# A DLRM interaction kernel: 64 more field pairs computed in batch rows, sums dealt anew over three engines, half-width last layers

## The chip, the cores and the metric

One core of a Trainium2 chip. The time is the device time of one execution in microseconds (us), median of the runs shown. The engines are named as in the profile: PE (TensorE matmul; PEld is its weight load), DVE (VectorE), ACT (ScalarE), POOL (GpSimd), SP (SyncE, which only issues DMAs here).

## What is computed

2048 examples look up one 64-element row in each of 40 tables. For each of the 780 field pairs (i, j) the interaction is `z = sum((e_i @ W_ij) * e_j)` with a 64x64 matrix of its own; then come three dense layers.

```
e = stack([tbl_f[ids[:, f]] for f in range(40)], axis=1)     # 2048 x 40 x 64
z[b, p] = sum_e((e[b, i_p] @ W[p]) * e[b, j_p])              # 780 pairs
h = relu(concat([z, dense_ctx]) @ W_top1 + b_top1)           # 796 -> 512
y = relu(h @ W_top2 + b_top2) @ W_top3                       # 512 -> 256 -> 1
```

Everything is float32.

## The kernel before

**Tiles.** The batch is cut into 4 groups of 512 rows. Fields are taken in 20 neighbours k (fields 2k and 2k+1 of `ORDER`). For each group the gathered rows of a neighbour pair are transposed on PE into `V` (128 = two fields x 64, 512 batch columns); the copy out of PSUM is ACT's in group 0 (L693) and DVE's in the others (L784).

**Units.** 780 *units* of 4 pairs each, 195 per group, are listed in `GROUP_UNITS`, and PE and DVE go through them in that order. There are two kinds.

- *Column units* ("a", and "d" for the diagonal): 131 per group. PE forms W applied to two left fields (16 matmuls, L897) in one of three PSUM slots `Ups`; DVE multiplies by `V` of the right fields into `P` (L813); PE then adds the 64 rows of each product with a selector matrix into `Zps` (L917). One such reduction, a *quad*, serves two units, so a group has 66 of them. `Zps` is filled in three parts per group (`PART_ENDS`), each copied to `z` by ACT.
- *Row units* ("b"): 64 per group, 16 left neighbours times 4 tiles of 128 batch rows. Batch rows lie on the partitions (16 matmuls, L890), DVE multiplies by the gathered rows of the last 8 fields in their natural layout, `VN` (L801) into one of three slots `PB`, and the 64 elements of each of 16 products are summed along the row. Who sums is fixed by the unit's number: ACT with 16 accumulating copies (L685), DVE with one reduce (L770), or POOL with six halving adds (L640, L641). In groups 1 to 3 every sixth unit is POOL's and the rest ACT's; in group 0 (`ramp_units`) 53 are ACT's and 11 DVE's. The sums land in `zB`, which PE transposes once a group (*ztr*, L927).

**The dense layers** of group g run on PE amid the units of group g+1: four steps of layer 1 (L939, 14 matmuls of 512 columns), two of layer 2 (L946) and one of layer 3, one step in every `MLP_APART` = 10 units. Each takes an `Ups` slot until ACT has applied bias and relu (L725, L727). Group 3's layers run alone at the end.

**Gathers.** POOL issues 8 indirect DMAs per neighbour pair and group (L665), in order, at places that a planner (`schedule`) works out from assumed costs; `SPACE_US` is its spacing per group. Four staging slots, and two copies of `V` for the first 16 neighbours, let them run ahead of the units.

**The start.** The first four neighbour pairs of group 0 are not gathered: SP loads their eight small tables whole (250 KB each, L562), DVE builds one-hot matrices (L759) and PE multiplies (L861).

**What waits for what.** PE may fill an `Ups` slot when DVE (or, for a dense step or ztr, ACT) has emptied it; DVE may write a `PB` slot when its sum is done:

```
pe.wait_ge(mul_done, x + 1)                      # slot last used by a unit
pe.wait_ge(mlp_out, g * MLP_STEPS + x + 1)       # slot last used by a dense step
...
if i >= 0 and on_act(i):                         # i: the row unit three earlier
    dve.wait_ge(sums_act, act_sums(i + 1))
...
steps += [(B_AT[i] + 1.5 + 0.2 * j, ("sum", i, j)) for i in range(len(B_AT)) if on_act(i) for j in range(4 * JP)]
steps += [(mlp_at(g, m) + 0.00001, ("mlp", g, m)) for g in range(GROUPS) for m in range(MLP_STEPS)]
```

The last two lines are of `act_order`: ACT's queue is written out in the order of the units' numbers, so a sum behind a dense step's relu waits with it.

SP also loads the weights `wf` in 336 pieces (L608) and the exchanged copies for the "d" units (L577).

Of the kernel before, what the change touches and what calls it, by code (L numbers as in the profile page):

```python
# [37 lines left out]
RAMP_TO, A_LAST = 10, 8  # L38


def ramp_units(a_items, b_items):
# [21 lines left out]
    while a < len(a_items) or i < len(b_items):  # L63
        if i < len(b_items) and a >= a0 + apart * (i - i0) and b_items[i][1] >= a_items[a][1]:
            out.append((b_items[i], i % 6 != 5))
            i += 1
        else:
            out.append((a_items[a], False))
# [4 lines left out]
def group_units(g):  # L73
# [3 lines left out]
    a_items = [item for k in reversed(range(PAIRS)) for item in row_items(k) if item[0] != "b"]  # L77
# [118 lines left out]
MLP_STEPS = N1 // P128 + N2 // P128 + 1  # L196
# [5 lines left out]
def w_layout(g):  # L202
# [3 lines left out]
    for unit in GROUP_UNITS[g]:  # L206
        item = unit[:2] if unit[0] == "b" else unit
# [810 lines left out]
```

## Time and profile before

| | us |
|---|---|
| median of 3 runs (1155.07 to 1156.13) | 1155.1 |
| the profiled execution's own time | 1155.85 |
| its span, first to last instruction | 1153.8 |
| busy PE / DVE / ACT / POOL | 1128.9 / 980.4 / 867.0 / 695.6 |
| start to first unit | 45.2 |
| units of groups 0, 1, 2, 3 | 251.3, 276.0, 274.1, 268.5 |
| from the last unit to the end | 38.8 |

Busy time is the union of an engine's instructions; a share near 100% may still hide short pauses. The four group times come from counting the unit's matmuls: unit 0 starts at 45.2, unit 35 at 91.2, unit 195 at 296.5, unit 275 at 430.2, unit 390 at 572.5, unit 585 at 846.6 and the last, 779, at 1115.1.

### The profile page before, as it was taken

To read this page: it belongs to the slowest core of one execution; us is meant where nothing else is said; L and a number is where in the kernel's file an instruction comes from. 1 tells how busy PE (TensorE), PEld (TensorE's weight loads), DVE (VectorE), ACT (ScalarE), POOL (GpSimd) and SP (SyncE) were. 2 spreads that over 40 slices of the span, in tenths; PEclk is the share of its full clock that TensorE was granted. 3 is DMA by queue.
4 is the path that set the end of the run, shared out by engine and by line. 5 is a ranking of instruction groups with operands and counts; after the bars stand their busy time and mean duration, and the time that the engine had idled before them with its cause. 6 is when DMAs were issued, how large, how long until landed. Compare 5 with 4: busy or idle time off the path is not lost.

```text
span 1153.8 us, 46094 instructions
## 1 busy us (share of the span) xinstructions
PE 1128.9 (98%) x17504; PEld 412.1 (36%) x17504; DVE 980.4 (85%) x899; ACT 867.0 (75%) x6885; POOL 695.6 (60%) x834
## 2 busy tenths in 40 slices
PE   6999999999999999999999999999999999999998
PEld 2333333333333333333333333333333333333333
DVE  8599999999775889999975779999986678999960
ACT  1488899889275879989556678999935678999951
POOL 7765566555667667777667656776666666641200
PEclk9999999999999999999999999999999999999999
DMA  6434233333323223333432223323242322322110
GB/s 174 126 91 104 69 93 88 74 79 81 101 70 80 74 60 92 92 86 75 113 90 62 68 66 88 89 64 98 70 118 60 82 67 67 89 76 77 54 32 0
DMA packets 77066, 93.40 MB, mean 81 GB/s; under 512 B 17008, under 2 KB 60800, under 8 KB 76716
## 3 DMA queue, kind: packets, MB, share of 16 engines
q1 hardware_dynamic: 57360, 70.50, 21.1%
q0 software_dynamic: 19456, 19.96, 9.1%
q8 instruction: 140, 2.29, 0.8%
q14 instruction: 78, 0.64, 0.2%
q10 hardware_dynamic: 32, 0.01, 0.0%
HBM read 79.91 MB, written 0.01 MB: 69 GB/s over the span
## 4 chain that ended last, share of the span: by engine, by line
PE 81%; DVE 8%; issue 5%; ACT 4%; DMA 1%; SPq 1%; DVEq 0%
PE Ups L897 33%; PE Zps L917 17%; PE Ups L890 15%; PE Ups L939 9%; DVE P L813 4%; ACT PB L685 3%; PE Ups L876 3%; PE Ups L861 3%; PE Ups L946 2%; DVE PB L801 2%; DMA P<-V 1%; DMA V<-tbl 1%; DVE zB L770 1%; SPq L577 0%; PE Ups L927 0%
## 5 line engine op out<-in xcount | busy, mean ns | idle before, releaser
L685 ACT ACTIVATE PB<-PB 128x64 f32<-128x64 f32 x3408 | 815.5, 242 | 95.4 <-DVE PB L801 92.2
L813 DVE TENSOR_TENSOR P<-Ups,V 128x1024 f32<-128x1024 f32 x504 | 598.5, 1215 | 91.1 <-PE Ups L897 88.5
L665 POOL DMA_INDIRECT stage<-tbl,idx x512 | 486.2, 950 | 276.5 <-PE Ups L897 96.5
L685 ACT ACTIVATION_READ_ACCUMULATOR PB<-PB 128x1 f32 x3408 | 641.4, 188 | 0.0
L897 PE MATMUL Ups<-V,wf 64*32 64x512 f32 x8384 | 535.2, 591 | 7.2 <-DVE P L813 2.9
L801 DVE TENSOR_TENSOR PB<-Ups,VN 128x1024 f32<-128x1024 f32 x256 | 311.6, 1217 | 22.4 <-PE Ups L890 19.9
L917 PE MATMUL Zps<-P,sel 64*32 64x512 f32 x4192 | 282.4, 590 | 0.0
L890 PE MATMUL Ups<-wf,V 64*32 64x512 f32 x4096 | 275.5, 590 | 1.8 <-DVE P L813 1.2
L897 PEld LDWEIGHTS Ups<-V,wf 64*32 64x32 f32 x8384 | 152.6, 106 | 286.4 <-issue 164.4
L640 POOL TENSOR_TENSOR PB<-PB 128x512 f32<-128x512 f32 (+4 forms) x160 | 97.5, 609 | 69.4 <-DVE PB L801 58.6
L917 PEld LDWEIGHTS Zps<-P,sel 64*32 64x32 f32 x4192 | 80.9, 107 | 138.7 <-issue 134.2
L890 PEld LDWEIGHTS Ups<-wf,V 64*32 64x32 f32 x4096 | 77.3, 107 | 137.9 <-issue 95.6
L665 POOL DMA_INDIRECT VN<-tbl,idx x96 | 90.6, 944 | 51.3 <-PE Ups L897 23.5
L939 PE MATMUL Ups<-z,w1s 128*128 128x512 f32 x224 | 99.6, 598 | 2.0 <-DVE P L813 1.3
L725 ACT ACTIVATE h<-Ups,b1s 128x512 f32<-128x512 f32 x16 | 11.0, 687 | 83.7 <-PE Ups L939 83.7
L939 PEld LDWEIGHTS Ups<-z,w1s 128*128 128x128 f32 x224 | 41.5, 190 | 58.7 <-issue 48.4
L784 DVE COPY V<-Ups 128x512 f32<-128x512 f32 x60 | 40.8, 681 | 17.6 <-PE Ups L876 17.3
L876 PEld LDWEIGHTS Ups<-ident,stage 128*128 128x128 f32 x256 | 27.3, 140 | 50.2 <-DVE P L813 28.3
L876 PE MATMUL Ups<-ident,stage 128*128 128x128 f32 x256 | 41.4, 285 | 0.3 <-DVE P L813 0.3
L861 PE MATMUL Ups<-P,V 125*64 125x512 f32 x128 | 31.1, 644 | 10.4 <-DVE P L759 10.4
L693 ACT COPY V<-Ups 128x512 f32<-128x512 f32 x20 | 11.4, 574 | 39.1 <-PE Ups L861 37.6
L946 PE MATMUL Ups<-h,w2s 128*128 128x512 f32 x64 | 29.2, 602 | 0.0
(36 smaller groups left out, 167.8 us busy)
## 6 DMA issues: line engine op xcount, KB each, us to landing
wf<-w_units SPq DMA_DIRECT2D x336, 160.0 KB
P<-V SPq DMA_DIRECT2D x80, 128.0 KB
stage<-tbl,idx POOLq DMA_INDIRECT x512
V<-tbl SPq DMA_DIRECT2D x8, 250.0 KB
w1s<-w SPq DMA_DIRECT2D x1, 1792.0 KB, 9.6
VN<-tbl,idx POOLq DMA_INDIRECT x96
w2s<-w SPq DMA_DIRECT2D x1, 512.0 KB, 9.4
idx<-ids SPq DMA_DIRECT2D x1, 240.0 KB, 14.8
```

What stands on the lines that cost most here:

```text
L640: pool.tensor_tensor(p[:, :, :e], p[:, :, :e], p[:, :, e:2 * e], ALU.add).then_inc(halved, 1)
L665: pool.indirect_dma_start(out=natural_rows(m, t)[:, D * f:D * f + D], out_offset=None, in_=tables[field][:, :], in_offset=bass.IndirectOff ...
L685: last = act.activation(p, p, ACT.Copy, accum_out=zB[:, t, at:at + 1])
L801: dve.tensor_tensor(PB[:, B_INDEX[n] % PB_SLOTS, :, :], Ups[:, slot, :, :], v, ALU.mult).then_inc(mul_done, 1)
L813: dve.tensor_tensor(p, Ups[:, slot, :, :rows], v, ALU.mult).then_inc(mul_done, 1)
L861: last = pe.matmul(Ups[D * f:D * f + D, slot, 0, :], V[:HOT_ROWS, j + f, D * c:D * c + D], hot(n)[:, f, :], start=c == 0, stop=c == HOT_TI ...
L876: last = pe.transpose(Ups[:, slot, 0, P128 * t:P128 * (t + 1)], natural_rows(m, t), ident[:, :])
L890: last = pe.matmul(Ups[out, slot, b, :], V[rows, v_slot(g, k), r0:r0 + 32], wf[rows, c % W_SLOTS, at:at + WB_COLS], start=True, stop=True)
L897: last = pe.matmul(Ups[out, slot, bank, :size], wf[rows, c % W_SLOTS, at + 32 * strip:at + 32 * strip + 32], V[rows, v_slot(g, pair), :siz ...
L917: last = pe.matmul(Zps[out, h, :size], sel[rows, 31 - to:63 - to], P[rows, a % P_SLOTS, strip % 2, :size], start=at == 0, stop=strip_ends( ...
L939: last = pe.matmul(Ups[:, slot, 0, :size], w1s[:, k % ZT, P128 * x:P128 * (x + 1)], z[:, k, :size], start=n == 0, stop=n == ZT - 1)
L946: last = pe.matmul(Ups[:, slot, 0, :size], w2s[:, k, P128 * (x - 4):P128 * (x - 3)], h1[:, k, :size], start=k == 0, stop=k == 3)
```

## The change

- 16 column units per group (those that pair the left neighbours 0 to 3 with 12 to 15) become 16 row units "c": left neighbours 15, 14, 13, 12 in four tiles, against the first 8 fields, whose gathered rows are now kept in `VL`, one copy for all groups. A group has 115 column units, 80 row units and 58 quads; the number of units stays 195. `Zps` is filled in two parts, and the step that folded part 0 (ACT L704, DVE L823) goes. The c sums and the dense features, now loaded beside them, take a seventh `z` tile of 80 rows and a second, smaller ztr per group.
- Sums are dealt by `SUM_TURN`: of 20 row units 15 go to ACT, 3 to DVE and 2 to POOL; in the later part of group 0 by `RAMP_TURN`, of 8 units 5, 2 and 1.
- In groups 1 to 3 one row unit follows every 1.32 column units (before: 1.86). In group 0 row units may run up to three left neighbours ahead.
- Layers 1 and 2 are cut in halves of 256 columns: 8 and 4 steps, layer 1 in 10 units' distance and layer 2 in 14.
- Each small table of the start is loaded in two pieces (rows 0 to 111 and 112 to 124); one table of each pair is issued by ACT, the other by SP.
- Gathers are spaced by 1.5 us in all groups. Those of the kept rows wait until the previous group's units are multiplied. The descriptor scratch of POOL's DMAs is set to 8192.

```diff
+LATE = 4
+C_KEYS = (15, 14, 13, 12)
-    out += [("a", k, jp) for jp in range(last - 1, k, -1)]
+    out += [("a", k, jp) for jp in range(last - 1, k, -1) if not (k < LATE and jp in C_KEYS)]
-RAMP_TO, A_LAST = 10, 8
+RAMP_TO, A_LAST, AHEAD, RAMP_TURN = 10, 2, 3, "AADAADAP"
+def ready(item, k):
+    return k <= (AHEAD if item[0] == "c" else item[1] + AHEAD)
...
-            out.append((b_items[i], i % 6 != 5))
+            out.append((b_items[i], RAMP_TURN[(i - i0) % len(RAMP_TURN)]))
...
+    b_items += [("c", k, t) for k in C_KEYS for t in range(TILES[g])]
-        while i < len(b_items) and a >= 3 + 1.86 * i:
+        while i < len(b_items) and a >= 3 + 1.32 * i:
...
-PART_ENDS = (QUADS - 2 * PART, QUADS - PART, QUADS)
+PART_ENDS = (QUADS - PART, QUADS)
...
+SUM_TURN = "AAADAAPAAADAAAPADAAA"
+def sums_by(i):
+    return RAMP_SUMS[i] if i < len(RAMP_SUMS) else SUM_TURN[(i - len(RAMP_SUMS)) % len(SUM_TURN)]
...
-MLP_STEPS = N1 // P128 + N2 // P128 + 1
+HALF = GB // 2
+L1_STEPS, L2_STEPS = 2 * N1 // P128, 2 * N2 // P128
+MLP_STEPS = L1_STEPS + L2_STEPS + 1
...
-MLP_APART = 10
+MLP_APART, LAST_APART = 10, 14
...
+def ztr_at(g, x):
+    return min(B_AT[b_end(g, x) - 1] + 7.2, TOTAL - 0.7)
...
-SPACE_US = (1.5, 1.6, 1.7, 1.8)
+SPACE_US = (1.5, 1.5, 1.5, 1.5)
...
+        VL = sb("VL", [P128, GB // P128, WB_COLS])
-        zB = sb("zB", [P128, GB // P128, B_PAIRS])
-        z = sb("z", [P128, ZT + 1, GB])
+        zB = sb("zB", [P128, GB // P128, B_PAIRS + C_ROWS])
+        z = sb("z", [P128, ZT, GB])
...
+        def hot_table(eng, r, f):
+            j = 2 * (JP - 1 - r) + f
+            table = tables[ORDER[2 * J0 + j]].rearrange("(p k) e -> p (k e)", k=HOT_TILES)
+            for rows in (slice(0, HOT_CUT), slice(HOT_CUT, HOT_ROWS)):
+                eng.dma_start(V[rows, HOT_TABLES + j, :], table[rows, :]).then_inc(hot_loaded[r], 16)
...
-                for f in range(2):
-                    sp.dma_start(V[:HOT_ROWS, HOT_TABLES + j + f, :],
...
+                hot_table(sp, r, 1)
...
+                if r == PAIRS - LATE and g:
+                    pool.wait_ge(mul_done, U0[g])
...
         def _(act):
+            for r in range(JP):
+                hot_table(act, r, 0)
...
-                    v = VN[:, g % 2, unit[2]:unit[2] + 1, :].to_broadcast([P128, 2, WB_COLS])
+                    v = VN[:, g % 2, unit[2]:unit[2] + 1, :] if unit[0] == "b" else VL[:, unit[2]:unit[2] + 1, :]
+                    v = v.to_broadcast([P128, 2, WB_COLS])
...
-                if n in Z0_BEFORE:
...
-                    dve.tensor_tensor(z0, Zps[:, 1, :SIZES[g]], z0, ALU.add).then_inc(z0_done, 1)
...
-                        last = pe.matmul(Ups[:, slot, 0, :size], w1s[:, k % ZT, P128 * x:P128 * (x + 1)], z[:, k, :size],
+                        last = pe.matmul(Ups[:, slot, 0, :HALF], w1s[:rows, k, P128 * m:P128 * (m + 1)],
+                                         z[:rows, k, cols], start=n == 0, stop=n == ZT - 1)
...
-    nc = bacc.Bacc("TRN2", target_bir_lowering=False, num_devices=1)
+    nc = bacc.Bacc("TRN2", target_bir_lowering=False, num_devices=1, dynamic_dma_scratch_size=8192)
```

## Rows read from the trace of the kernel before

**Rows 1.** The page's first part: busy time, share of the span, instructions.
```profile
PE 1128.9 (98%) x17504; PEld 412.1 (36%) x17504; DVE 980.4 (85%) x899; ACT 867.0 (75%) x6885; POOL 695.6 (60%) x834
```

**Rows 2.** Busy time of each engine by stage (window, length, engines, clock, DMA).
```profile
0.00:45.20 45.20, 34.21 (x152) 12.61 (x153) 30.67 (x44) 6.58 (x11) 33.67 (x39) 1.00 0.62 176
...
91.20:296.50 205.30, 200.31 (x3496) 70.91 (x3504) 197.86 (x176) 177.96 (x1437) 121.59 (x129) 1.00 0.34 87
296.50:430.20 133.70, 132.91 (x1842) 48.54 (x1834) 99.27 (x91) 85.45 (x669) 92.06 (x112) 1.00 0.30 75
430.20:572.50 142.30, 142.10 (x2524) 51.50 (x2516) 139.37 (x127) 126.94 (x1040) 103.01 (x127) 1.00 0.34 88
572.50:846.60 274.10, 273.26 (x4348) 100.79 (x4340) 236.92 (x217) 212.15 (x1707) 187.31 (x230) 1.00 0.32 81
846.60:1115.10 268.50, 266.46 (x4295) 98.62 (x4287) 231.75 (x208) 215.55 (x1739) 127.92 (x165) 1.00 0.28 73
1115.10:1154.00 38.90, 35.59 (x152) 14.69 (x136) 2.36 (x2) 5.62 (x9) 0.00 (x0) 0.99 0.01 1
...
440.00:560.00 120.00, 119.80 (x2136) 43.15 (x2142) 118.47 (x109) 111.70 (x923) 87.88 (x109) 1.00 0.32 84
```

**Rows 3.** Waits over the span, then one of 440 to 560: total, times, longest.
```profile
DVE P L813 <- PE Ups L897: 88.6, 53, 6.5
ACT h L725 <- PE Ups L939: 83.7, 16, 6.8
...
DVE P L813 <- PE Ups L897: 0.3, 1, 0.3
```

**Rows 4.** Timeline of PE, then of DVE, near 475 us: start, duration, instructions.
```profile
472.93 1.06 PE L897 MATMUL Ups<-V,wf 64*32 64x512 f32 x16
473.79 1.06 PE L890 MATMUL Ups<-wf,V 64*32 64x512 f32 x16
...
475.44 1.21 DVE L801 TENSOR_TENSOR PB<-Ups,VN 128x1024 f32<-128x1024 f32 x1
476.57 0.68 DVE L784 COPY V<-Ups 128x512 f32<-128x512 f32 x1
477.17 1.21 DVE L813 TENSOR_TENSOR P<-Ups,V 128x1024 f32<-128x1024 f32 x1
```

**Rows 5.** Groups by line: busy, mean ns of one, idle before.
```profile
L685 ACT ACTIVATE PB<-PB 128x64 f32<-128x64 f32 x3408 | 815.5, 242 | 95.4 <-DVE PB L801 92.2 <-ACT z L730 1.2 <-issue 1.2
...
L876 PE MATMUL Ups<-ident,stage 128*128 128x128 f32 x256 | 41.4, 285 | 0.3 <-DVE P L813 0.3
...
L770 DVE TENSOR_REDUCE zB<-PB 128x16 f32<-128x1024 f32 x11 | 13.3, 1208 | 0.0
```

**Rows 6.** Chain that ended last: two dense steps amid the units.
```profile
402.61 3.63 PE Ups L946 x8
...
606.01 6.21 PE Ups L939 x14
```

**Rows 7.** Timeline of the end: PE, then one weight load, then one ACT copy.
```profile
1113.17 1.09 PE L927 MATMUL Ups<-ident,zB 128*128 128x128 f32 x8
...
1118.80 24.30 PE L939 MATMUL Ups<-z,w1s 128*128 128x512 f32 x56
1142.93 7.03 PE L946 MATMUL Ups<-h,w2s 128*128 128x512 f32 x16
...
1125.34 0.19 PEld L939 LDWEIGHTS Ups<-z,w1s 128*128 128x128 f32 x1 [0.24 <-issue]
...
1118.93 1.01 ACT L711 COPY z<-Zps 128x1024 f32<-128x1024 f32 x1 [3.62 <-PE Zps L917]
```

**Rows 8.** The start: the chain, then DVE's and PE's first steps in the timeline.
```profile
3.16 6.27 DMA V<-tbl
...
9.53 5.40 DVE L759 TENSOR_SCALAR P<-V,ranks 125x1024 f32<-125x1024 int32 x8 [2.87 <-DMA V<-tbl]
10.43 16.91 PE L861 MATMUL Ups<-P,V 125*64 125x512 f32 x64 [10.43 <-DVE P L759]
...
42.47 0.66 PE L869 MATMUL Ups<-ident,V 128*128 128x128 f32 x4
```

More of the change, by code:

```diff
@@ L121, in z_place, with z_column, z_columns_free @@
     part, at = z_part(block // 4)
-    if part == 0:
-        return 32 * (block % 4) + at + PART_ENDS[0] * half, 0
-    return 32 * (block % 4) + at, 2 * part - 1 + half
+    return 32 * (block % 4) + at, 2 * part + half
+def z_column(unit):
+    if unit[0] == "b":
+        return 4 * JP * (B_ROWS - 1 - unit[1])
+    return B_PAIRS + 4 * LATE * C_KEYS.index(unit[1])
+def z_columns_free(g, unit):
+    return 2 * g - (unit[0] == "b")
 def quad_units(q):
@@ L347, in schedule @@
     steps += [(red_at(q), ("red", *divmod(q, QUADS))) for q in range(GROUPS * QUADS)]
-    steps += [(ztr_at(g), ("ztr", g, 0)) for g in range(GROUPS)]
+    steps += [(ztr_at(g, x), ("ztr", g, x)) for g in range(GROUPS) for x in range(2)]
     steps += [(mlp_at(g, m), ("mlp", g, m)) for g in range(GROUPS) for m in range(MLP_STEPS)]
@@ L378, in schedule @@
         count[step[0]] += 1
[L379 removed]
+        if step[0] == "main" and UNITS[step[2]][1][0] in ROWS and on_pool(B_INDEX[step[2]]):
             owed.append((now + 2.0, B_INDEX[step[2]]))
@@ L388, in schedule @@
         for extra in range(max(room, 1)):
-            if issued == GROUPS * PAIRS or step[0] == "ztr" or not stage_free(issued, pair):
+            if issued == GROUPS * PAIRS or step[0] == "ztr" or not room_for(issued, pair, count["main"]):
                 break
@@ L430, with z_rows, build @@
 Z_COUNT = {s: n + 1 for n, s in enumerate(Z_STEPS)}
-Z0_BEFORE = {quad_units(_g * QUADS + PART_ENDS[0] - 1)[-1] + LAG + 1: _g for _g in range(GROUPS)}
-def z0_tile(g):
-    return ZT if g % 2 else 0
 def z_tiles(step):
-    return (ZB_TILE, ZB_TILE + 1) if step[0] == "zb" else (2 * step[2] - 1, 2 * step[2])
-def build(nc, ids, ids_hot, tables, dense_t, w_units, w1, b1, w2, b2, w3, y):
+    if step[0] == "z":
+        return (2 * step[2], 2 * step[2] + 1)
+    return (ZB_TILE + 2,) if step[2] else (ZB_TILE, ZB_TILE + 1)
+def z_rows(tile):
+    return C_ROWS if tile == ZT - 1 else P128
+def build(nc, ids, ids_hot, tables, dense, w_units, w1, b1, w2, b2, w3, y):
     fp32, i32 = mybir.dt.float32, mybir.dt.int32
@@ L499, in build @@
         natural = [sem(f"natural{n}") for n in range(JP)]
+        late = [sem(f"late{n}") for n in range(LATE)]
         wf_loaded = [sem(f"wf_loaded{n}") for n in range(W_SLOTS)]
@@ L915, in _ @@
                             rows = slice(D * h, D * h + D)
-                            to = at if part else at + PART_ENDS[0] * h
-                            last = pe.matmul(Zps[out, h, :size], sel[rows, 31 - to:63 - to],
+                            last = pe.matmul(Zps[out, h, :size], sel[rows, 31 - at:63 - at],
                                              P[rows, a % P_SLOTS, strip % 2, :size],
@@ L921, in _ @@
                 elif kind == "ztr":
-                    pe.wait_ge(sums_act, act_sums(B0[g + 1]))
-                    pe.wait_ge(sums_dve, dve_sums(B0[g + 1]))
-                    wait(pe, sums_pool, pool_sums(B0[g + 1]))
-                    for h in range(2):
+                    end = b_end(g, x)
+                    pe.wait_ge(sums_act, act_sums(end))
+                    pe.wait_ge(sums_dve, dve_sums(end))
+                    wait(pe, sums_pool, pool_sums(end))
+                    if x:
+                        pe.wait_ge(dense_loaded, 16 * (g + 1))
@@ L926, in _ @@
+                    for h in range(1 if x else 2):
+                        at, rows = (B_PAIRS, C_ROWS) if x else (P128 * h, P128)
                         for t in range(TILES[g]):
-                            last = pe.transpose(Ups[:, slot, h, P128 * t:P128 * (t + 1)],
-                                                zB[:, t, P128 * h:P128 * (h + 1)], ident[:, :])
+                            last = pe.transpose(Ups[:rows, slot, h, P128 * t:P128 * (t + 1)],
+                                                zB[:, t, at:at + rows], ident[:, :])
@@ L1013 @@
     y = nc.dram_tensor("y", [B, 1], mybir.dt.float32, kind="ExternalOutput").ap()
-    build(nc, t["ids"], t["ids_hot"], [t[f"tbl_{f}"] for f in range(F)], t["dense_t"], t["w_units"], t["w1"], t["b1"],
+    build(nc, t["ids"], t["ids_hot"], [t[f"tbl_{f}"] for f in range(F)], t["dense"], t["w_units"], t["w1"], t["b1"],
           t["w2"], t["b2"], t["w3"], y)
```

217 lines of the change are left out of this document (112 added, 105 removed).

## Prediction

> **What bounds the kernel now.** I read the page's busy times first [rows 1]: PE 98%, DVE 85%, ACT 75%. A share over the span hides that the stages differ, so the windows by stage come next [rows 2]. The reader should compare two stretches of group 1. Where the dense layers of group 0 are woven in (296.5 to 430.2, 80 units) PE is full and DVE is busy for 99.3 of 133.7 us. Behind them (430.2 to 572.5, 115 units) PE is full, but DVE too is busy for 139.4 of 142.3 us, and ACT for 126.9. The waits say the same [rows 3]: over the span DVE waits 88.6 us for PE, in 440 to 560 it waits 0.3. So the kernel has one bound, PE, amid dense steps, and two that are nearly equal elsewhere. What is taken off PE counts only where DVE and ACT can follow.
>
> **Prices.** In a full stretch PE starts a new step of 16 matmuls every 0.86 us, DVE a multiply every 1.13 us, and a `V` copy holds it for 0.60 [rows 4]. ACT's 3408 accumulating copies take 815.5 us, so a row unit's sum of 16 costs ACT 3.83 us; a neighbour pair's transposes cost PE 41.4/64 = 0.65; DVE's reduce is as long as a multiply (1208 ns), so I charge it 1.13 [rows 5]. A layer-1 step costs 6.2 us amid units and a layer-2 step 3.6 [rows 6]; alone, layer 1 takes (1142.93 - 1118.80)/4 = 6.03, so entering one costs about 0.17 [rows 7].
>
> **What a unit costs each engine,** where row and column units are mixed. Before, 64 of 183 units are row units (0.35); after, 80 of 184 (0.435). There are 20 transposes and copies per 195 units.
> - PE, before: 0.86 x (1 + 0.65/2) + 0.07 = 1.21. After: 0.86 x (1 + 0.565/2) + 0.07 = 1.17.
> - DVE, before: 1.13 + 0.06 = 1.19. After, with 15% of the sums: + 0.435 x 0.15 x 1.13 = 1.27.
> - ACT, before: 0.35 x 5/6 x 3.83 = 1.12. After: 0.435 x 0.75 x 3.83 = 1.25, with copies and relus about 1.29.
>
> So 8 quads a group (6.9 us, 27.5 in all) leave PE, but outside layer 1 the pace goes over to ACT and DVE, which get slower per unit. That is the core of this forecast.
>
> **Groups 1 and 2.** First a test on the kernel before. PE's work in a group is (195 + 65.5) x 0.86 + 20 x 0.65 + 1.1 (ztr) + 4 x 6.2 + 2 x 3.6 + 0.9 = 271 us; measured 276.0 and 274.1, so about 4 are lost where two engines alternate as the bound. After:
> - about 86 units until layer 1 is through: PE, 86 x 1.17 + 8 half steps of 3.2 (6.03/2 + 0.17) = 126;
> - 54 units with layer 2: PE 54 x 1.17 + 4 x 1.9 = 71, ACT 54 x 1.25 + 3 = 70.5, DVE 68.6: 71;
> - 47 units without dense steps: ACT 47 x 1.25 + 2 (z copies of 1.0 [rows 7]) = 61, DVE 60, PE 55: 61;
> - the last 8, column units only: PE 8 x 1.5 x 0.86 + 0.6 = 11.
>
> Sum 269. The loss is unknown: nothing if the finer dense steps smooth it, 8 if three near-equal engines trip over each other; I take 3, nearer to the 4 of now, as a half step starves DVE for half as long. 272.3 against 275 is -2.8 in each of the two (bounds -6 and +2).
>
> **Group 3** has fewer transposes in it already (268.5 [rows 2]), and without copies DVE is easier; ACT at 1.29 binds the last 100 units against 1.17 now, while the dense part wins as above. I take -1.8 (bounds -5 and +3).
>
> **Group 0** has no dense steps. Its first 35 units stay as they are. In the other 160 DVE is busy for 197.9 of 205.3 us [rows 2]. Of the 68 row units there `RAMP_TURN` gives DVE 17 sums where it had 8: +10.2 us, less 0.6 for the folding add that goes. That makes 207.5 with DVE never idle; PE has 6.9 us less to do there and will seldom keep it waiting, so I take 209.5, or +4 (bounds +1 and +9). ACT has 43 sums there against 44, and is no bound.
>
> **The start.** DVE waits 2.87 us for the first small table, which lands 6.27 us after its issue; from 10.43 PE goes on without a pause until the first unit [rows 8]. Two queues and even pieces can give at most these 2.87; ACT's four tables, issued early, may delay the one that DVE needs first, so the least is 0. All 125 rows stand on one issue now, and both tables of the first pair must land; I take -2.6. By the Trainium skill's page DMA: Bandwidth & Descriptors (section Why a DMA increments its semaphore by 16 and not by 1) a copy runs on the largest number of engines up to 16 that divides its slowest dimension, 5 for 125 rows and 16 for 112; the slow landing agrees, and by it the whole 2.87 would go. The same page's section Rules for kernel authors speaks against the split: two transfers to disjoint partitions share the same engines and serialize, and spreading over queues saves only issue time; by that the start saves about nothing and the sum below is 2.6 higher. No row here decides between them.
>
> **The end.** The lone dense steps have the same columns and tiles; a weight load of 0.19 us fits behind a 256-column matmul of 0.43/2 = 0.215 [rows 7]. Only the last relu is shorter: -0.3.
>
> **Costed at nothing.** The c multiplies cost DVE what the column multiplies they replace cost (1.13 each). The late gathers wait for the previous group's last multiply and block POOL's queue behind them, the POOL sums included; they are needed at the first row unit of left neighbour 3, the 48th, which follows column unit 3 + 1.32 x 48 = 66, so at unit 114 of their group, over 140 us later, and POOL is busy for only 187 of 274 us [rows 2]. Without that slack a PE wait per late pair would show. The dense load on SP's queue waits for the previous ztr, done some 20 units earlier. The second ztr (0.6 us) lies in a stretch that ACT paces; the halved descriptor scratch costs nothing as long as gathers go out no closer than now.
>
> **Sum.** -2.6 + 4 - 2.8 - 2.8 - 1.8 - 0.3 = -6.3. The profiled execution took 1155.85, so 1149.5; the median of the runs is 0.75 lower, so 1149. The case's own range, with the bounds not all on one side, is 1141 to 1158.
>
> **Rivals.**
> 1. *PE stays the bound everywhere* and all its saved work shows: 27.5 less 2.4 (small ztrs) less 3 (18 more entries to dense steps at 0.17) plus the start: 1130. For it: DVE has 25% and ACT 36% idle in the dense stretch, and dense steps now reach over 140 of 195 units instead of 70. Against it: nothing banks that idle time, with three `Ups` and three `PB` slots.
> 2. *ACT falls behind its queue* (slower). In 440 to 560 ACT is busy for 111.7 of 120 us [rows 2], 93%; with 0.326 sums of ACT per unit instead of 0.292 it would need 104% at the present pace. ACT's order is fixed, so a late ACT also keeps dense steps and ztrs in their `Ups` slots; PE can fill two others (some 2.3 us) and then stops, and DVE behind it. It decides once ACT lags by more than these 2.3 us; the `PB` ring allows about 4. The price is 1.7 us at each of some 6 such steps behind layer 1, in three groups, and as much as half of that again where DVE idles after it: +15 on my sum less what PE would have saved, 1167.
> 3. *Gains and losses cancel*: no gain at the start, group 0 at +6, groups 1 to 3 at -1 to -2 each: 1155, within 0.2%.
> 4. *Half steps cost a weight load each.* Now 14 loads of 0.19 and 14 matmuls of 0.43 take 6.03 us, so the loads are hidden [rows 7]. If a 256-column matmul did not hide its own, a half step would cost 14 x (0.215 + 0.19) = 5.7 instead of 3.0, +27 us at the lone end alone: 1176 or more. The Trainium skill's page TensorE: Matmul & The Clock Gate (section The mechanism) has weight loads overlap a running matmul only when the row group differs, which full-height steps do not satisfy; the trace disagrees, for by that rule the present step would take 14 x 0.62 = 8.7.
>
> **How the numbers follow.** The difference that runs of this kernel can tell is 0.2%, 2.3 us. Chances: my forecast 0.54, rival 1 0.12, rival 2 0.21, rival 3 0.10, rival 4 0.03. Of my forecast's own range about 0.72 lies below 1152.8, 0.17 within 0.2%, and 0.11 above. Faster: 0.39 + 0.12 + a little of rival 3 = 0.53. Same: 0.09 + 0.09 = 0.18, with a little of rival 2 0.19. Slower: 0.06 + 0.19 + 0.03 = 0.28. The range reaches to rival 1 and rival 2 and leaves half of the tail of each and rival 4 out: 1131 to 1166.
>
> **What would show it.** First unit at 42 to 43 us instead of 45.2. Group 0 some 4 us longer with DVE at 98% or more. In groups 1 to 3, between layer 2's last step and the group's end, ACT at 97% or more and PE with pauses of over 0.1 us per unit; amid layer 1, PE full with a half step of 3.2. DVE's wait for PE shrinks from 88.6 to about 60. The forecast is wrong if PE is full behind layer 2 too (rival 1), if PE's longest waits follow ACT's relus or z copies (rival 2), if a half step takes 5 us (rival 4), or if PE waits for a gather.

## The result: 3% slower, and the profile after

The changed kernel takes 1189.8 us (median; 1189.0 to 1191.5) against 1155.1: a ratio of 1.030, 95% interval 1.029 to 1.0312. Forecast were 1149 and a range of 1131 to 1166, so both the sign and the range missed. The profiled execution took 1190.5 us.

First the busy times, against [rows 1]:

```profile
PE 1132.6 (95%) x17296; PEld 441.7 (37%) x17296; DVE 1025.5 (86%) x939; ACT 951.3 (80%) x7549; POOL 682.8 (57%) x810
```

PE has 208 instructions fewer and is busy for 3.7 us more. DVE has 40 more (44 reduces more, the adds gone) and is busy for 45 us more. Now the windows by stage, against [rows 2] (window, length, busy time of PE, PEld, DVE, ACT, POOL, granted clock, DMA share, GB/s): start, units 0 to 34, the rest of group 0, groups 1, 2 and 3, end.

```profile
0.00:43.70 43.70, 33.57 (x156) 12.55 (x158) 30.59 (x44) 6.61 (x11) 31.29 (x38) 1.00 0.62 181
43.70:89.70 46.00, 43.83 (x740) 14.67 (x741) 41.96 (x37) 36.24 (x278) 31.55 (x36) 1.00 0.30 75
89.70:299.40 209.70, 198.90 (x3368) 64.19 (x3373) 205.74 (x184) 176.10 (x1412) 146.65 (x176) 1.00 0.35 87
299.40:584.50 285.10, 275.03 (x4310) 108.06 (x4309) 251.06 (x230) 243.69 (x1964) 187.53 (x220) 1.00 0.32 80
584.50:871.30 286.80, 276.80 (x4315) 109.45 (x4302) 250.69 (x229) 240.50 (x1937) 188.76 (x220) 1.00 0.32 80
871.30:1149.40 278.10, 268.00 (x4221) 104.05 (x4228) 242.42 (x217) 238.47 (x1920) 97.03 (x123) 0.99 0.25 67
1149.40:1188.70 39.30, 36.43 (x228) 28.71 (x212) 3.07 (x3) 9.70 (x33) 0.00 (x0) 1.00 0.00 1
```

| stage | forecast | measured change |
|---|---|---|
| start | -2.6 | 45.2 to 43.7: -1.5 |
| group 0 | +4 | 251.3 to 255.7: +4.4 |
| group 1 | -2.8 | 276.0 to 285.1: +9.1 |
| group 2 | -2.8 | 274.1 to 286.8: +12.7 |
| group 3 | -1.8 | 268.5 to 278.1: +9.6 |
| end | -0.3 | 38.8 to 39.3: +0.5 |

So nearly the whole miss lies in groups 1 to 3: +31.4 us where -7.4 was forecast. The prediction cut a group into four stretches of 86, 54, 47 and 8 units and gave them 126, 71, 61 and 11 us. Group 1 in these stretches, after:

```profile
299.40:433.40 134.00, 131.80 (x1948) 57.09 (x1948) 110.72 (x102) 106.98 (x853) 83.96 (x97) 1.00 0.32 80
433.40:510.60 77.20, 73.81 (x1182) 27.40 (x1174) 69.54 (x64) 67.07 (x541) 54.44 (x66) 1.00 0.32 80
510.60:573.40 62.80, 58.66 (x1018) 20.05 (x1005) 59.81 (x56) 59.26 (x488) 41.57 (x49) 1.00 0.30 74
573.40:584.50 11.10, 10.75 (x186) 3.51 (x193) 10.99 (x11) 10.38 (x88) 7.57 (x9) 1.00 0.46 117
```

And the first two of them in the kernel before, where the layers of group 0 all lie in the first:

```profile
296.50:437.10 140.60, 139.81 (x1974) 51.10 (x1966) 106.17 (x97) 92.07 (x724) 97.17 (x120) 1.00 0.29 74
437.10:503.10 66.00, 65.87 (x1184) 23.63 (x1176) 65.15 (x60) 62.40 (x513) 49.55 (x61) 1.00 0.34 89
```

The stretches that hold dense steps are 8.0 and 6.2 us over the forecast; the other two, 1.8 and 0.1. In the second one after, no engine is full: DVE 69.5, ACT 67.1, PE 73.8 of 77.2. The waits of DVE over the span, against [rows 3] (total, times, longest):

```profile
DVE P L880 <- PE Ups L959: 56.3, 62, 3.0
DVE PB L868 <- PE Ups L952: 41.8, 25, 10.7
DVE V L850 <- PE Ups L938: 16.1, 10, 2.4
DVE PB L868 <- ACT PB L750: 4.1, 10, 0.8
```

The second and third of them in the kernel before:

```profile
DVE PB L801 <- PE Ups L890: 19.9, 22, 10.7
DVE V L784 <- PE Ups L876: 17.3, 6, 4.5
```

The wait for `P` has fallen as forecast (88.6 to 56.3), but that for `PB` has risen from 19.9 to 41.8, and waits for ACT's sums are short: DVE still waits for PE, although PE has less to do. And DVE's 55 reduces are as long as charged (line group, against [rows 5]):

```profile
L836 DVE TENSOR_REDUCE zB<-PB 128x16 f32<-128x1024 f32 x55 | 66.4, 1207 | 0.0
```

**The account used below.** DVE's own work is its count of multiplies and copies at the pitches of [rows 4] (1.13 and 0.60) and of reduces at 1.13; the time of a dense step is from its first matmul to the first of the next step; PE's total is all its steps at 0.86, 0.59 (transposes), 1.02 (ztr), with the dense steps as measured. For group 1 before: DVE's work 234.2, dense steps 32.9, PE's total 270.0, measured 276.0. By this account DVE idles there for 41.8 us; the profile's busy time, which shows a multiply as 1.21 us, leaves 37.4.

### The profile page after: what moved, and what is told of

It reads as the page before. It is cut to its first block, busy times and chain, and to the rows that moved or that the text cites. A ratio compares the mean times of both kernels' runs of the same rounds, so it can differ in the third digit from the quotient of the medians.

```text
span 1188.7 us, 46418 instructions
## 1 busy us (share of the span) xinstructions
PE 1132.6 (95%) x17296; PEld 441.7 (37%) x17296; DVE 1025.5 (86%) x939; ACT 951.3 (80%) x7549; POOL 682.8 (57%) x810
## 4 chain that ended last, share of the span: by engine, by line
PE 61%; DVE 16%; issue 11%; ACT 10%; DMA 1%; SPq 0%; ACTq 0%; DVEq 0%
PE Ups L959 21%; PE Ups L952 14%; PE Zps L975 10%; ACT PB L750 10%; PE Ups L1003 9%; DVE PB L868 7%; DVE P L880 6%; DVE zB L836 3%; PE Ups L923 3%; PE Ups L1012 2%; PE Ups L938 2%; PE Ups L989 0%; DMA V<-tbl 0%; SPq L637 0%; DMA P<-V 0%
## 5 line engine op out<-in xcount | busy, mean ns | idle before, releaser
L750 ACT ACTIVATE PB<-PB 128x64 f32<-128x64 f32 x3728 | 892.3, 242 | 114.4 <-DVE PB L868 109.0
L750 ACT ACTIVATION_READ_ACCUMULATOR PB<-PB 128x1 f32 x3728 | 701.5, 188 | 0.0
L880 DVE TENSOR_TENSOR P<-Ups,V 128x1024 f32<-128x1024 f32 x440 | 527.7, 1215 | 55.0 <-PE Ups L959 52.7
L959 PE MATMUL Ups<-V,wf 64*32 64x512 f32 x7360 | 480.2, 593 | 20.3 <-DVE PB L868 10.8
L728 POOL DMA_INDIRECT stage<-tbl,idx x384 | 364.8, 950 | 201.8 <-issue 85.5
L952 PE MATMUL Ups<-wf,V 64*32 64x512 f32 x5120 | 346.4, 594 | 18.6 <-DVE P L880 7.4
L868 DVE TENSOR_TENSOR PB<-Ups,VN 128x1024 f32<-128x1024 f32 x256 | 310.9, 1215 | 45.2 <-PE Ups L952 41.8
L728 POOL DMA_INDIRECT VL<-tbl,idx x128 | 121.0, 945 | 67.0 <-issue 19.0
L1003 PE MATMUL Ups<-z,w1s 128*128 128x256 f32 (+1 forms) x448 | 103.5, 385 | 0.3 <-DVE PB L868 0.3
L1003 PEld LDWEIGHTS Ups<-z,w1s 128*128 128x128 f32 (+1 forms) x448 | 83.0, 190 | 31.2 <-DVE P L880 9.2
L868 DVE TENSOR_TENSOR PB<-Ups,VL 128x1024 f32<-128x1024 f32 x64 | 77.7, 1213 | 2.2 <-ACT PB L750 1.9
L836 DVE TENSOR_REDUCE zB<-PB 128x16 f32<-128x1024 f32 x55 | 66.4, 1207 | 0.0
(39 smaller groups left out, 256.2 us busy)
```

The source lines that it names most:

```text
L728: pool.indirect_dma_start(out=natural_rows(m, t)[:, D * f:D * f + D], out_offset=None, in_=tables[field][:, :], in_offset=bass.IndirectOff ...
L750: last = act.activation(p, p, ACT.Copy, accum_out=zB[:, t, at:at + 1])
L836: dve.tensor_reduce(zB[:, t, at:at + 4 * JP], PB[:, i % PB_SLOTS, :, :].rearrange("p b (j e) -> p (b j) e", e=D), AX.X, ALU.add).then_inc( ...
L868: dve.tensor_tensor(PB[:, B_INDEX[n] % PB_SLOTS, :, :], Ups[:, slot, :, :], v, ALU.mult).then_inc(mul_done, 1)
L880: dve.tensor_tensor(p, Ups[:, slot, :, :rows], v, ALU.mult).then_inc(mul_done, 1)
L952: last = pe.matmul(Ups[out, slot, b, :], V[rows, v_slot(g, k), r0:r0 + 32], wf[rows, c % W_SLOTS, at:at + WB_COLS], start=True, stop=True)
```

## Experiments

**Theory 1:** the reduces that moved to DVE cost their full length, in the dense stretches too, since DVE's idle time amid dense steps can't be used. **Theory 2:** the finer dense steps cost it. **Theory 3:** three engines about equally loaded hold each other up, ACT above all. Later also: why PE's 27 us less bring nothing.

**1. Thin reduces** (the changed kernel).

```diff
-  PB[:, i % PB_SLOTS, :, :].rearrange("p b (j e) -> p (b j) e", e=D), AX.X, ALU.add
+  PB[:, i % PB_SLOTS, :, :].rearrange("p b (j e) -> p (b j) e", e=D)[:, :, :4], AX.X, ALU.add
```

> The changed kernel, but DVE's reduce of a row unit sums only 4 of the 64 elements of each product (the other 60 are left out of 56 of the 320 row units); nothing else moves. Theory 1 (DVE sets the pace: its 56 reduces at 1.13 us each lie on the path, and its idle time at the dense steps is not refilled): a thin reduce costs some 0.2, so about 0.9 x 56 = 52 us of DVE time go, less what then waits for PE amid layer 1: 1140 to 1156. Theory 2 (the doubled number of dense steps, each starving DVE and holding an Ups slot, costs the time): 1180 or more. Theory 3 (ACT late, PB slots held): ACT has the same work, 1178 or more.

1154.0 us; 0.9992 (0.9983 to 1.0002) of the kernel before. The line group shows what was taken away, some 55 us:

```profile
L836 DVE TENSOR_REDUCE zB<-PB 128x16 f32<-128x64 f32 x55 | 11.4, 208 | 0.0
```

With it the time falls by 35.8 us, more than the 34.7 that the change had lost, and dense halves, deal, order and ACT's work are still as in the change. So DVE's reduces are what the change lost, and that part of theory 1 holds. Their full length does not show: 35.8 of 55 us do. In units 0 to 79 of groups 1 to 3, amid layer 1, the 15 reduces had cost 8.3 us, in the rest of these groups 21 had cost 13.4. And the kernel is only level, with 208 matmul instructions fewer than before.

**2. Full-width layers** (the changed kernel).

```diff
-HALF = GB // 2
-L1_STEPS, L2_STEPS = 2 * N1 // P128, 2 * N2 // P128
+HALF = GB
+L1_STEPS, L2_STEPS = N1 // P128, N2 // P128
...
-MLP_APART, LAST_APART = 10, 14
+MLP_APART, LAST_APART = 10, 10
...
```

> The changed kernel with the dense layers in full width again, 4 + 2 + 1 steps, 10 units apart as before the change. Theory 1: DVE's work is the same and its idle time per group is nearly so (longer steps, fewer of them): 1183 to 1197. Theory 2: the steps' number is the cause, so the loss of groups 1 to 3 goes: 1158 to 1168.

1191.3 us; 1.0315 (1.0298 to 1.0332), where the change as it is takes 1189.8. Theory 2 falls.

**3. The new deal in the kernel before**, with its 64 row units a group.

```diff
+def turn(i):
+    return "AAADAAPAAADAAAPADAAA"[(i - len(RAMP_SUMS)) % 20]
...
-    return i % 6 != 5
+    return turn(i) == "A"
...
-    return i >= len(RAMP_SUMS) and not on_act(i)
+    return i >= len(RAMP_SUMS) and turn(i) == "P"
```

> The kernel before with only the sums of groups 1 to 3 dealt as in the change (of 20 row units 15 ACT, 3 DVE, 2 POOL). Theory 1: 29 reduces more on DVE, 33 us; those amid dense steps (some 40% of the units) hide in DVE's idle time there, the others show: 1168 to 1180. Theories 2 and 3: nothing of their causes is added and ACT is relieved of 16 sums: 1152 to 1158.

1174.8 us; 1.0167 (1.015 to 1.0184). 29 more reduces of 1.13 us are 33 us; 19.8 show, 0.68 us of each, although PE was busy for 99% of these groups before, and ACT has less to do (808 us busy instead of 867). Where they show: units 0 to 79 of groups 1, 2 and 3 are 2.7, 0.9 and 0.1 us longer with 11 reduces among them (12.4 us), the rest 4.9, 5.5 and 5.0 with 18 (20.3 us). So DVE's reduces cost time in this kernel too, but most of what lies amid the dense steps is hidden, as expected here, and against the "dense stretches too" of theory 1.

**4. Cheaper reductions in the kernel before:** of the 66 quads of a group, 8 are cut from 16 matmul instructions to 2, as many quads as the change saves.

```diff
+                    thin = x % 8 == 4
-                    for strip in range(2 * len(units)):
+                    for strip in range(1 if thin else 2 * len(units)):
...
-                        for h in range(2):
+                        for h in range(1 if thin else 2):
```

> The kernel before with 8 of the 66 reductions of each group cut to a single pair of matmuls (7/8 of their adding is left out), which takes from PE what the change takes and leaves DVE, ACT and the dense steps alone. 32 x 7/8 x 0.86 = 24 us leave PE. Theory 1 (DVE already sets the pace outside the dense stretch): only the part amid dense steps and some of the alternation shows: 1139 to 1149. If PE sets the pace everywhere, nearly all shows: 1129 to 1134.

1154.7 us; 0.9995 (0.9985 to 1.0004), above both expected ranges: 24 us less for PE are worth nothing. The page's first part, against [rows 1]:

```profile
PE 1127.5 (98%) x17056; PEld 429.1 (37%) x17056; DVE 980.5 (85%) x899; ACT 866.9 (75%) x6885; POOL 695.2 (60%) x834
```

With 448 matmul instructions fewer PE is "busy" for 1.4 us less. That is the trap of the first reading: the ends of matmuls are modelled, a step of 0.86 us pitch is shown as 1.06 [rows 4], and pauses shorter than the difference vanish into it. A PE at 98% wasn't a PE without slack.

**5. Late sums of group 0 to POOL** (the kernel before; 8 of its 11 DVE sums there).

```diff
+RAMP_FIRST = 12
...
-    return i >= len(RAMP_SUMS) and not on_act(i)
+    return i >= RAMP_FIRST and not on_act(i)
```

> The kernel before with 8 of the 11 sums that DVE has in group 0 (those behind the first 12 row units) given to POOL. DVE's path theory: 8 x 1.13 = 9 us leave the engine that sets the pace, some of it behind pauses: 1146 to 1150. If instead POOL's halving adds make the gathers of group 0 late, PE waits for them: 1155 or more.

1149.3 us; 0.9952 (0.9936 to 0.9969). Units 35 to 194 take 200.1 instead of 205.3 us: of 9.0 us taken off DVE 5.2 show. What holds the rest was not tried; PE is shown busy for 198.2 of the 200.1 us, a share that run 4 says not to trust. It is the first version faster than both, by 0.5%.

**6. DVE's sums placed ahead of layer-1 steps** (the changed kernel; 24 there on DVE, of the rest five sixths on ACT).

```diff
-SUM_TURN = "AAADAAPAAADAAAPADAAA"
+SUM_TURN = "AAAAAP"
+AT_DENSE = {}
...
+        ds = {max(x for x in range(len(B_AT)) if B_AT[x] <= int(mlp_at(g, m)) - 1)
+              for g in range(GROUPS - 1) for m in range(L1_STEPS)}
...
```

> The changed kernel with its 240 sums of groups 1 to 3 dealt by place: DVE has 24 instead of 36, one at the last row unit ahead of each layer-1 half step; POOL has 36 instead of 24, ACT 180 as in the change. DVE's path theory, additive form (DVE's work plus its idle time at each dense step): a reduce that runs while PE is in a dense step costs nothing, so up to 36 x 1.13 us less what of it was hidden already: 1157 to 1168. Rival (only the number of reduces counts, not their place): 12 fewer, 1.0 each: 1176 to 1181.

1191.0 us; 1.031 (1.0293 to 1.0327). No gain in the total, which lies above both expectations. ACT has its 180 sums as in the change, but they crowd behind layer 1, where they cost it 0.435 x 5/6 x 3.83 = 1.39 us a unit. Two windows of group 1:

```profile
420.00:500.00 80.00, 75.60 (x1190) 30.53 (x1182) 67.99 (x62) 73.99 (x603) 57.51 (x72) 1.00 0.31 78
500.00:585.00 85.00, 79.19 (x1328) 26.59 (x1321) 74.21 (x67) 82.00 (x677) 61.75 (x79) 0.96 0.31 77
```

In the second ACT is busy for 82.0 of 85, and over the span DVE waits 13.8 us for ACT's sums instead of 4.1: ACT has become a limit there. What the placing is worth is seen ahead of it, in units 0 to 79 of group 1 (the change, run 1, this run):

```profile
299.40:422.40 123.00, 120.80 (x1804) 51.83 (x1798) 102.80 (x95) 98.65 (x787) 78.48 (x91) 1.00 0.33 82
283.90:404.20 120.30, 119.69 (x1802) 52.49 (x1802) 98.14 (x95) 97.86 (x781) 78.68 (x91) 1.00 0.33 83
299.40:419.90 120.50, 119.73 (x1802) 52.60 (x1802) 105.37 (x97) 86.80 (x687) 79.48 (x92) 1.00 0.32 83
```

The change has five reduces there, run 1 five thin ones, this run seven of full length, each started up to 1.9 us into a half step of 3.2 (one in group 2 starts 0.9 us ahead). DVE is busy for 7.2 us more than in run 1, and the stretch is as long; in groups 2 and 3 it takes 120.5 and 120.0 us, in run 1 121.0 and 119.8, in the change 123.9 and 122.4. So a reduce that runs while PE is in a dense step costs next to nothing here, as expected: DVE's idle time there can be used. Only two of the change's five fall so; three reduces at other places, 1.0 us each over a thin one, would make up the 2.4 to 3.0 us that it takes more. ACT too has 11 us less to do there than in run 1, and how much that helps was not tried apart.

**7. The start alone** (the kernel before with the split table loads).

```diff
+        def hot_table(eng, r, f):
...
+            for rows in (slice(0, HOT_CUT), slice(HOT_CUT, HOT_ROWS)):
+                eng.dma_start(V[rows, HOT_TABLES + j, :], table[rows, :]).then_inc(hot_loaded[r], 16)
```

> The kernel before with only the start of the change: small tables in two pieces, half of them issued by ACT. The first unit moves from 45.2 to 43.7 in the changed kernel; nothing behind it changes: 1153.0 to 1154.2 where before is 1155.0. If the start is given back later (gathers or weights late): 1155.

1154.5 us; 0.9996 (0.9986 to 1.0005), between the two expectations. The first unit comes at 42.7 instead of 45.2, but units 0 to 34 then take 47.3 instead of 46.0, and the rest of the gain is lost in the measurement.

**8. Half-width layers alone** (the kernel before; 8 + 4 + 1 steps, 10 and 14 units apart, gathers as they were).

```diff
-MLP_STEPS = N1 // P128 + N2 // P128 + 1
+HALF = GB // 2
+L1_STEPS, L2_STEPS = 2 * N1 // P128, 2 * N2 // P128
+MLP_STEPS = L1_STEPS + L2_STEPS + 1
...
-MLP_APART = 10
+MLP_APART, LAST_APART = 10, 14
...
```

> The kernel before with only the dense layers in half width (8 + 4 + 1 steps, 10 and 14 units apart). Additive form: DVE's idle time per layer-1 step is its length less some 2 us of lead, so 4 x (6.2 - 2) = 17 a group becomes 8 x (3.2 - 2) = 10, and layer 2 goes from 3 to about 0: up to -9 a group, 1128 to 1148. Rival (the lead is not rebuilt between steps, as the full-width run of the changed kernel hints with its +1.5): 1152 to 1157.

1195.0 us; 1.0346 (1.0329 to 1.0363), far above both expectations. By its total, half steps look ruinous. By group, 276.4 and 276.2 in the first two are nearly as before, and group 3 is 37 us longer. The timeline of PE there (start, duration, instructions, idle before and what ended it):

```profile
882.66 1.08 PE L883 MATMUL Ups<-ident,stage 128*128 128x128 f32 x4 [2.82 <-DMA stage<-tbl,idx]
884.62 1.96 PE L904 MATMUL Ups<-V,wf 64*32 64x512 f32 x16 [0.88 <-DVE V L791]
886.51 4.46 PE L948 MATMUL Ups<-z,w1s 128*128 128x256 f32 x14
...
903.59 1.09 PE L883 MATMUL Ups<-ident,stage 128*128 128x128 f32 x4 [6.45 <-DMA stage<-tbl,idx]
905.55 1.96 PE L904 MATMUL Ups<-V,wf 64*32 64x512 f32 x16 [0.88 <-DVE V L791]
907.23 1.99 PE L897 MATMUL Ups<-wf,V 64*32 64x512 f32 x16
```

PE waits for gathers, as the planner puts fewer of them under a dense step of half the length while group 3's spacing is 1.8 us. And after each of these two pauses 16 matmuls take 1.96 instead of 1.06 us [rows 4]. The granted clock says why:

```profile
870.00:890.00 20.00, 14.81 (x179) 7.09 (x164) 11.03 (x11) 9.59 (x79) 10.66 (x15) 0.83 0.29 74
```

A mean of 0.83 in this window, and in the three that follow it up to 950: part of the time at the lower level, 1.2 GHz, after pauses of 2.8 and 6.5 us. So the loss is late gathers, made dearer by the clock. Run 12 tests that.

**9. No sums on DVE** (the changed kernel; POOL and ACT take all behind unit 35).

```diff
-RAMP_TO, A_LAST, AHEAD, RAMP_TURN = 10, 2, 3, "AADAADAP"
+RAMP_TO, A_LAST, AHEAD, RAMP_TURN = 10, 2, 3, "AAPAAAAP"
...
-SUM_TURN = "AAADAAPAAADAAAPADAAA"
+SUM_TURN = "AAPAAAPAAAPAAAPAAAPA"
```

> The changed kernel with no sums on VectorE behind unit 35: of 20 row units 15 sums go to ScalarE as in the change and 5 to GpSimd (20 a group instead of 8), and of 8 in the later part of group 0 6 and 2. Nothing is left out. Theory 1 (a group takes VectorE's own work plus some 40 us that it idles, whatever PE has to do): 12 reduces of 1.13 us less a group, so groups 1 to 3 at 272 to 278, 273 to 279 and 265 to 271, group 0's late part below 205, total 1143 to 1158: level with the kernel before or a little better, although PE has 27 us less to do. Rival (GpSimd's sums come late behind its gathers and hold the PB slots): VectorE's waits for POOL grow and the time stays between 1165 and 1190. Rival (row units cost as such, whoever sums): 1180 or more.

1193.0 us; 1.0329 (1.0312 to 1.0346): theory 1's figure missed, and by the total alone the last rival (row units cost as such) would stand. Units 35 to 194, then groups 1, 2 and 3:

```profile
89.30:305.20 215.90, 198.51 (x3360) 64.48 (x3368) 186.64 (x165) 204.48 (x1663) 172.66 (x226) 0.98 0.33 84
305.20:593.70 288.50, 274.70 (x4312) 110.75 (x4304) 239.40 (x219) 244.88 (x1968) 225.18 (x290) 1.00 0.31 80
593.70:883.90 290.20, 279.00 (x4316) 111.19 (x4304) 238.43 (x217) 241.01 (x1937) 231.11 (x296) 0.98 0.32 79
883.90:1152.30 268.40, 264.13 (x4225) 105.26 (x4232) 228.85 (x206) 237.92 (x1927) 137.51 (x197) 1.00 0.27 70
```

And DVE's waits for POOL, in group 0 (from 89), then in groups 1 and 2; in group 3 there are none:

```profile
DVE PB L868 <- POOL zB L702: 19.1, 11, 3.0
...
DVE PB L868 <- POOL zB L702: 24.3, 17, 3.2
```

These 43 us are as much as this run is slower than run 1 (39 us), which has DVE's reduces thinned instead. Where POOL still gathers (busy for 231 of 290 us in group 2), its sums come late and keep `PB` slots. In group 3, where it has less to gather, nothing waits for it, and taking 12 reduces (13.5 us) off DVE brings 278.1 down to 268.4, inside theory 1's 265 to 271 and level with the 268.5 of before, with all 80 row units of the change. So the row units don't cost as such; their sums do, on whichever engine has no room.

**10. Shorter dense steps in the kernel before.**

```diff
-MLP_APART = 10
+MLP_APART, THIN = 10, 4
...
+                        if g < GROUPS - 1 and 1 <= n <= THIN:
+                            continue
```

> The kernel before, with 4 of the 14 matmuls of each layer-1 step left out in the layers of groups 0 to 2 (the twelve steps amid units; those alone at the end stay whole), so that part of the concatenated input is missing there. PE loses 48 matmuls of 0.43 = 20.6 us, a little less than the 24 us that the cut reductions took from it without any gain. Theory 1 (VectorE idles as long as PE is at dense steps, and that idle time is what stands beside its work): nearly all of it shows, 1133 to 1140. Rival (the loss comes from engines that are about equally loaded and trip over each other, so PE time is worth little wherever it goes): 1149 to 1155. Rival (PE simply is the bound amid dense steps but not behind them): also 1133 to 1140, with VectorE's idle time per group unchanged near 40 us and its work spread out, which the account of its idle time tells from theory 1.

The expectation miscounted: each of the 7 input tiles takes two matmul instructions, so 8 of the 14 were left out, not 4, and PE loses 96 x 0.43 = 41 us. Measured: 1126.8 us; 0.9745 (0.9727 to 0.9764), so 28 of 41 us show, where none of run 4's 24 did. In group 1 the dense steps are 13.8 us shorter and DVE's idle time falls from 41.8 to 32.5 us, with its work unchanged. So that idle time goes with the dense steps, as theory 1 has it. Of the other 13 us most is a wait that wasn't there before, in the waits of PE:

```profile
PE Ups L876 <- DMA stage<-tbl,idx: 9.2, 8, 2.6
```

PE and then DVE at one shortened step:

```profile
343.96 2.84 PE L941 MATMUL Ups<-z,w1s 128*128 128x512 f32 x6
346.74 1.09 PE L897 MATMUL Ups<-V,wf 64*32 64x512 f32 x16
347.62 1.06 PE L917 MATMUL Zps<-P,sel 64*32 64x512 f32 x16
350.05 0.63 PE L876 MATMUL Ups<-ident,stage 128*128 128x128 f32 x4 [1.36 <-DMA stage<-tbl,idx]
```

```profile
344.70 1.22 DVE L801 TENSOR_TENSOR PB<-Ups,VN 128x1024 f32<-128x1024 f32 x1
347.93 1.23 DVE L813 TENSOR_TENSOR P<-Ups,V 128x1024 f32<-128x1024 f32 x1 [2.02 <-PE Ups L897]
350.71 0.69 DVE L784 COPY V<-Ups 128x512 f32<-128x512 f32 x1 [1.55 <-PE Ups L876]
```

DVE runs dry 2.0 us during the step. PE comes back, makes one unit and a reduction, and then waits 1.4 us for a gather that the longer step used to hide; DVE waits for PE once more.

**11. The best of the parts** (the kernel before with the edits of runs 5 and 7).

> The kernel before with two small parts: the eight small tables of the start each loaded in two pieces, one table of each pair issued by ScalarE's queue and one by SyncE's (as in the change), and the 8 late VectorE sums of group 0 given to GpSimd. Nothing is left out. If the two add up: 1149.3 for the sums, less 0.6 for the start, 1148 to 1150. If a lighter VectorE in group 0 lets the early start stay won: 1146 to 1148. If they collide (GpSimd late at the start of its gathers): 1150 or more.

1148.9 us; 0.9948 (0.9932 to 0.9965). It beats both kernels, and no more than run 5 alone (0.9952): the first unit comes at 43.2, units 0 to 34 take 46.7 instead of 46.0, and what is left is below what a run tells.

**12. Half-width layers with even gathers** (run 8 with the change's spacing).

```diff
-SPACE_US = (1.5, 1.6, 1.7, 1.8)
+SPACE_US = (1.5, 1.5, 1.5, 1.5)
```

> The kernel before with half-width layers 1 and 2 (10 and 14 apart), and the gathers spaced by 1.5 us in all groups instead of 1.5 to 1.8. Nothing is left out. Theory 1 (half-width steps are neutral, and what they lost in group 3 was gathers that came late, since a shorter dense step covers fewer of them): group 3 back at 267 to 272, total 1152 to 1159. Rival (half steps cost by themselves when a group has ScalarE copies in it): group 3 over 285 and the total over 1170.

1161.1 us; 1.0052 (1.0035 to 1.0068). Group 3:

```profile
854.30:1120.50 266.20, 266.06 (x4354) 109.64 (x4345) 229.73 (x204) 217.10 (x1745) 90.49 (x122) 1.00 0.26 69
```

266.2 instead of 305.5: late gathers it was, and the even spacing is what lets half steps in. The total is 2 us above the expected span, as groups 1 and 2 take 279.2 and 277.8 us against 276.0 and 274.1. With the old spacing the same half steps took 276.4 and 276.2 there (run 8), so finer steps account for 0.4 and 2.1 us of it; the other 2.8 and 1.6 came with the new spacing.

## Why the prediction was wrong

**The step that failed** is the costing of groups 1 to 3: "outside layer 1 the pace goes over to ACT and DVE", with each stretch charged at its largest engine and 3 us a group for losses. Amid dense steps that charged PE alone (126 us) and took DVE's 86 x 1.27 = 109 us as done beside it, reduces included. In fact DVE's work and the dense steps stood nearly one after the other: DVE has two finished `Ups` slots at most when a dense step starts, uses them up, idles, and must regain its lead afterwards against a PE that is no faster than itself. A group took some us more than the larger of PE's total and the sum of DVE's work and the dense steps. For group 1 (for run 9 group 3, where nothing waits for POOL), in us:

| kernel | DVE's work | dense steps | their sum | PE's total | measured |
|---|---|---|---|---|---|
| before | 234.2 | 32.9 | 267.1 | 270.0 | 276.0 |
| after | 247.8 | 33.7 | 281.5 | 264.1 | 285.1 |
| thin reduces (1) | 236.8 | 33.7 | 270.5 | 264.1 | 277.8 |
| full width (2) | 247.8 | 32.5 | 280.3 | 263.4 | 285.5 |
| new deal in before (3) | 246.0 | 32.9 | 278.9 | 270.0 | 283.7 |
| cheaper reductions (4) | 234.2 | 32.9 | 267.1 | 264.0 | 276.1 |
| no DVE sums (9) | 225.5 | 33.8 | 259.3 | 256.6 | 268.4 |
| thin dense steps (10) | 234.2 | 19.1 | 253.3 | 256.2 | 266.7 |
| half steps, even (12) | 234.2 | 34.0 | 268.2 | 271.2 | 279.2 |

The measured time lies 3.6 to 5.2 us above the larger of the two where DVE's sum leads by 9 us or more, and 6 to 10.5 above it where the two are within 7 us of each other (some 3 us of the 10.5 are the waits for gathers of run 10). The kernel before was such a tie (267 and 270). The change took 6 us off the one side and put 14 on the other. Both numbers were in the prediction (the pitches, and 15% of 80 sums a group); what lacked was their sum with the dense steps, which needed no experiment: DVE's 99.3 busy of 133.7 us [rows 2] are 34 us idle, and the dense steps there take 32.9. This is a fit to these runs and no bound. Run 6 stands outside it: in units 0 to 79 of group 1 DVE's work (80 multiplies, 9 copies, 7 reduces) and the dense steps there are 103.7 + 22.4 = 126.1 us and the stretch takes 120.5, as its reduces run inside the steps; behind them, with ACT full, the group loses it again (285.8 in all). What stays open is the remainder, 3.6 to 10.5 us a group and so about as large as the loss itself: theory 3 has its place there, but what sets its size from kernel to kernel was not settled. That ACT has a part in it is seen in the page's chain of work that ended last, which has 10% ACT where the kernel before has 4%:

```profile
PE 61%; DVE 16%; issue 11%; ACT 10%; DMA 1%; SPq 0%; ACTq 0%; DVEq 0%
```

The forecast for the second stretch, 71 us, would by this sum have been higher: DVE's work 68.6 and layer 2's steps 7.7 make 76.3; measured 77.2. For the first: 108.9 + 25.5 = 134.4; measured 134.0. The sum was found after the fact, from these runs.

**The loss of 3 us a group** went with it: a finer dense step does not starve DVE less in sum. DVE's idle time in group 1, by the account above, is 37.3 us after and 37.7 with full-width steps.

**Group 0** came out as forecast, +4.4 for +4: 17 reduces where there were 9 behind unit 35 (the prediction counted 8; with 9 its 207.5 us of DVE work are 206.4), DVE busy for 205.7 of 209.7 us (98%, as said). There are no dense steps in it, and the rule of the largest engine holds.

**The start** was over-sized: -1.5 for -2.6. One trace does not fix this size: the first unit comes at 44.4 to 45.3 us in the seven traces with the old start, at 42.7 to 43.8 in the seven with the new one. Its three rows in the change, against [rows 8] (chain; timeline of DVE; of PE):

```profile
3.13 5.20 DMA V<-tbl
...
8.43 4.29 DVE L825 TENSOR_SCALAR P<-V,ranks 125x1024 f32<-125x1024 int32 x6 [1.19 <-DMA V<-tbl]
...
9.56 2.83 PE L923 MATMUL Ups<-P,V 125*64 125x512 f32 x6 [9.56 <-DVE P L825]
```

The landing fell from 6.27 to 5.20 us, and DVE starts at 8.43 instead of 9.53: 1.1 of the 2.87 us went. That its wait shrank further, to 1.19, is no gain, as DVE came to it 0.6 us later. The Trainium skill's page DMA: Bandwidth & Descriptors gave two answers. By its section Why a DMA increments its semaphore by 16 and not by 1, all of the wait could go; by its section Rules for kernel authors, that transfers to disjoint partition halves share the same engines and serialize, none. The measurement lies between the two; which of queue, pieces and engines did how much was not tried apart.

**The end** is +0.5 for -0.3: a size within 1 us.

**Rivals.** Rival 1 (PE's saved time shows) is refuted by run 4, on the kernel before. Rival 2 had the right sign and a figure (1167) closer than mine, but for the most part the wrong engine: run 1 leaves ACT's work as it is and is 36 us shorter. DVE waits for ACT's sums for 4.1 us in all, and ACT is busy for 67.1 of 77.2 us behind layer 1, not 97%. Its mechanism is there in small: PE waits some 8 us in all for ACT's copies and relus, and its longest two waits behind the start (2.3 and 1.8 us) are among them, which the prediction had named as rival 2's sign; DVE keeps PE waiting for some 32 us. Run 6 shows where ACT becomes a limit. Rival 2's price does not come out at the 15 named: 1.7 x 6 x 3 and half as much again are 45.9 us, less PE's 27.5 makes 18, and that gives its 1167. Rival 4 fell: the lone end takes 24.47 us for 112 matmuls of 256 columns, 3.06 a half step, with their 0.19 us loads hidden. The section The mechanism of the Trainium skill's page TensorE: Matmul & The Clock Gate would have them exposed by its line that loads overlap running matmuls only when the row group differs, as full-height loads do not change it; these runs show the opposite.

**Costed at nothing:** the late gathers did cost nothing in the change (in groups 1 to 3 PE never waits for a gather). But "no closer than now" was the wrong worry: run 8 shows that half steps with the old spacing make gathers late by up to 6.5 us, so the even spacing was a needed part of the change, not a free one.

**What would show it.** First unit "at 42 to 43" came at 43.7; half steps of 3.2 came; DVE's wait for PE at "about 60" came for `P` alone (56.3) and not for all three targets, 125.8 before and 114.2 after, which is the sum to watch; ACT at 97% did not come (59.3 of 62.8 us, 94%, in the 47 units without dense steps).

## What to carry to other kernels

Where a second engine is fed through few slots by a first one that now and then does long work of its own, add that work to the second engine's busy time, and compare the sum with the first engine's total: the idle time amid such work is room only for work that is placed to run inside it, as in run 6. Before paying an engine with work from another, remove the work from the first without paying (as in run 4); if that gains nothing, that trade can only lose. And check a busy share near 100% by the pitch of its steps, not by their shown durations.

## What was not expected of the hardware

- A PE share of 98% stayed 98% (1128.9 to 1127.5 us) when 448 of its 17504 matmul instructions, 24 us at their pitch, were taken out.
- Two pauses of 2.8 and 6.5 us were each followed by steps at half the pace (1.96 instead of 1.06 us for 16 matmuls) and a mean granted clock of 0.83 to 0.84 over the 80 us from 870: late gathers of some 17 us of waits in all became 37 us in group 3.
- Seven reduces of 1.21 us that DVE ran while PE was in dense steps left an 80-unit stretch at 120.5 us, where five thin ones of 0.21 us gave 120.3 (with ACT busy for 11 us more).
- A reduce over 64 of the 1024 elements takes 208 ns where the full one takes 1207: 16 times less input, 5.8 times less time.
